# Cross attention of a decoder layer: another order for the eight users of one PSUM bank

**Profile.** One profiled execution on the slowest core, in us unless ns is written; L12 is line 12 of the kernel. 1 busy time (PEld: TensorE's weight loads), 2 busy tenths in 40 slices (PEclk: granted clock), 3 DMA queues, 4 the chain that ended last, 5 costly groups with the idle time before them and its releaser, 6 DMA issues. The chain is left out here.

```text
span 1748.9 us, 46425 instructions
## 1 busy us (share of the span) xinstructions
PE 1558.6 (89%) x17664; PEld 1188.6 (68%) x17664; DVE 1126.7 (64%) x2617; ACT 901.1 (52%) x2175; POOL 757.3 (43%) x916
## 2 busy tenths in 40 slices
PE   4899999996999999999999999848999999999991
PEld 2577777774466666666666666527888888898891
DVE  5566666664878888778877888843444444444443
ACT  2345544544466666666666666633444444444444
POOL 6334334431676555776577657630212212212212
PEclk9899999998799999999999999978999999999996
DMA  6666666653554555555555455347767767767745
GB/s 179 184 183 193 187 190 184 188 161 70 158 155 135 141 141 137 157 153 141 140 162 152 140 140 159 112 146 259 270 230 250 273 227 253 276 220 259 276 136 178
DMA packets 205509, 318.93 MB, mean 182 GB/s; under 512 B 61000, under 2 KB 174056, under 8 KB 205288
## 3 DMA queue, kind: packets, MB, share of 16 engines
q1 hardware_dynamic: 182696, 248.71, 47.0%
q0 software_dynamic: 21504, 66.19, 12.6%
q10 hardware_dynamic: 1088, 1.07, 0.2%
HBM read 224.52 MB, written 91.03 MB: 180 GB/s over the span
## 5 line engine op out<-in xcount | busy, mean ns | idle before, releaser
L1169 DVE TENSOR_REDUCE cross_mx<-cross_bank_max 112x2 f32<-112x750 f32 x512 | 460.4, 932 | 118.7 <-PE cross_bank_max L1286 116.7
L988 ACT ACTIVATE cross_probs<-cross_bank_score 125x448 f32<-125x448 f32 x768 | 406.5, 545 | 237.5 <-PE cross_bank_score L1276 234.8
L1460 POOL DMA_INDIRECT acc<-experts_y,experts_dest_i x64 | 99.6, 1556 | 439.2 <-ACT experts_y L1497 369.4
L1276 PE MATMUL cross_bank_score<-cqst,ckst 97*125 97x448 f16 x768 | 282.0, 369 | 5.3 <-ACT cross_probs L988 2.4
L1537 DVE TENSOR_TENSOR experts_hid<-experts_bank_h,experts_gated 128x256 f32<-128x256 f32 (+1 forms) x288 | 113.6, 395 | 259.5 <-ACT experts_gated L1486 256.4
L1286 PE MATMUL cross_bank_max<-ckst,cqst 96*112 96x375 f16 x1024 | 256.6, 333 | 18.2 <-DVE cross_mx L1169 13.9
L1569 PE MATMUL experts_bank_h<-experts_x_hi,experts_w_more 128*128 128x256 f16 (+1 forms) x1536 | 234.0, 264 | 0.0
L1302 PE MATMUL cross_bank_out<-cross_probs,cross_val 125*32 125x112 f32 x6144 | 200.7, 263 | 0.1
L1569 PE MATMUL experts_bank_h<-experts_x_lo,experts_w_more 128*128 128x256 f16 (+1 forms) x768 | 196.3, 264 | 0.0
L1486 ACT ACTIVATE experts_gated<-experts_bank_h 128x256 f32<-128x256 f32 (+1 forms) x288 | 103.7, 360 | 164.8 <-PE experts_bank_h L1569 160.7
L1286 PEld LDWEIGHTS cross_bank_max<-ckst,cqst 96*112 96x112 f16 x1024 | 128.6, 133 | 77.9 <-DVE cross_mx L1169 29.0
(11 more groups left out here) (241 smaller groups left out, 3038.8 us busy)
## 6 DMA issues: line engine op xcount, KB each, us to landing
experts_w_more<-w_halves SPq DMA_DIRECT2D x24, 3072.0 KB, 12.1
w<-w_halves SPq DMA_DIRECT2D x12, 3072.0 KB, 12.6
cross_ew<-in_experts POOLq DMA_DIRECT2D x32, 768.0 KB, 5.2
w_halves<-cross_ew_half POOLq DMA_DIRECT2D x32, 768.0 KB
ckst<-cross_k SPq DMA_DIRECT2D x96, 187.5 KB
cross_v<-front_v SPq DMA_DIRECT2D x24, 531.2 KB
cross_val<-cross_v SPq DMA_DIRECT2D x32, 398.4 KB
front_src<-in_ctx_t SPq DMA_DIRECT2D x24, 500.0 KB, 8.9
```

Of the source, the lines that this page charges most:

```text
L988: nc.scalar.activation(probs[:, e % PROBS], bank_score[e % 2][0:SC, 0:4 * T], ACT.Exp, scale=CROSS_SCALE).then_inc(probs_ready, 1)
L1169: nc.vector.tensor_reduce(mx[:, b % nb, 2 * n:2 * n + 2], bank_max[n % 2][0:T, :, 0:S], AX.X, ALU.max).then_inc(max_read, 1)
L1276: nc.tensor.matmul(bank_score[e % 2][0:SC, 0:pair_w], kst[:, p, g, k * SC:(k + 1) * SC], qst[:, p, g, :], start=True, stop=True).then_inc( ...
```

**Starting point.**

- time before, median of 3 runs: 1753.63 us (1750.42 to 1756.35)
- profiled execution, its own time: 1750.65 us
- its span: 1748.9 us
- PE busy: 1558.6 us (89%)
- DVE busy: 1126.7 us (64%)
- ACT busy: 901.1 us (52%)
- POOL busy: 757.3 us (43%)
- PE, DVE, ACT busy of 100 us of cross attention (800 to 900 us): 93.0, 83.3, 66.1 us

**Reference program.**

```python
q = query @ qw.T + qb; k = key @ kw.T + kb; v = value @ vw.T + vb      # 16 heads of 16
q1, q2 = q[..., :8], q[..., 8:];  k1, k2 = k[..., :8], k[..., 8:]
a1 = softmax(einsum('bhtd,bhsd->bhts', q1, k1) / sqrt(8))
a2 = softmax(einsum('bhtd,bhsd->bhts', q2, k2) / sqrt(8))
out = einsum('bhts,bhsd->bhtd', a1 - lam * a2, v) * (1 - LAMBDA_INIT)
x = layernorm(x + out.transpose(0, 2, 1, 3).reshape(B, T, D) @ out_proj_weight.T + out_proj_bias)
scores = x.reshape(-1, 256) @ gate_w.T                                 # then top 2 of 8 experts
```

**Modification.** The steps are put in the order turn, row1, score, out1, heads, row0, proj, out0, where it was score, row1, out1, heads, proj, row0, out0, turn. The turned LayerNorm output moves from slot 22 of one turn to slot 0 of the next, and the gate scores from slot 0 to slot 5 of the same turn. The turned maxima of half 0 come in slot 14, ahead of the projection in slot 15, where the projection was in 13 and they in 15. out1, heads and out0 are each a slot later. The statistics are aggregated in slot 17 and the LayerNorm applied in slot 22 (15 and 20 before), the operations of the routing start five slots later, and the load of `x_in` is issued behind the row of half 0.

```diff
--- before.py
+++ after.py
@@ -660,13 +660,14 @@
 GROUPS, CHUNKS = UNITS // 4, S // SC
 PARTS = GROUPS * CHUNKS
 CROSS_SCALE = 1.0 / (DH // 2) ** 0.5
-STEP_AT = {"score": (0, -2), "row1": (3, 0), "out1": (7, -1), "heads": (11, -1), "proj": (13, -1),
-           "row0": (15, 1), "out0": (18, 0), "turn": (22, -1)}
-READ_AT = {"score": (1, -2), "row1": (4, 0), "out1": (8, -1), "heads": (12, -1), "proj": (14, -1),
-           "row0": (16, 1), "out0": (19, 0), "turn": (23, -1)}
+STEP_AT = {"turn": (0, -2), "row1": (3, 0), "score": (5, -2), "out1": (8, -1), "heads": (12, -1),
+           "row0": (14, 1), "proj": (15, -1), "out0": (19, 0)}
+READ_AT = {"turn": (1, -2), "row1": (4, 0), "score": (6, -2), "out1": (9, -1), "heads": (13, -1),
+           "row0": (15, 1), "proj": (16, -1), "out0": (20, 0)}
 EVACUATE_AT = ((14, 0), (2, -1))
-AGGREGATE_AT, NORMALISE_AT = 15, 20
-RANK_AT = 5
+AGGREGATE_AT, NORMALISE_AT = 17, 22
+RANK_AT = 6
+ROUTE_FROM, WEIGH_AT, PLACE_FROM = 7, 16, PARTS + 6
 LAMBDA_AT = ((0, 4), (0, 5), (0, 6))
 ROUTE_GROUPS = ((0, 8), (8, 16), (16, 24), (24, 28), (28, 30), (30, 32))
 ROUTE_MOST = 8
@@ -835,8 +836,10 @@
                         load_cross(sp, b, cross_k, cross_q, kst, qst, loaded[p])
                     sp.dma_start(val[:, p, 0:CHUNKS * VROW].rearrange("p (c n) -> p c n", c=CHUNKS),
                                  cross_v.rearrange("(b c p) n -> p b c n", c=CHUNKS, p=SC)[:, b]).then_inc(val_loaded[p], 16)
+
+                def load_x(b):
                     wait(sp, x_bias_ready, b - nb + 1)
-                    sp.dma_start(x_in[:, p], x1[bass.ts(b, T), :]).then_inc(x_loaded[p], 16)
+                    sp.dma_start(x_in[:, b % nb], x1[bass.ts(b, T), :]).then_inc(x_loaded[b % nb], 16)
 
                 def row(b, h):
                     p = b % nb
@@ -851,6 +854,8 @@
                         load(c + lead + 1)
                     if on(c + 1):
                         row(c + 1, 0)
+                    if on(c + lead + 1):
+                        load_x(c + lead + 1)
                     if on(c - 1):
                         b = c - 1
                         wait(sp, y_ready, b + 1)
@@ -999,12 +1004,12 @@
                         if (c, e) == LAMBDA_AT[1]:
                             wait(act, lam_ready, 2)
                             nc.scalar.activation(lam[:, 2:4], lam[:, 0:2], ACT.Exp).then_inc(lam_ready, 1)
-                        for name in ("row1", "heads", "row0", "turn", "score"):
+                        for name in ("row1", "score", "heads", "row0", "turn"):
                             at, lag = READ_AT[name]
                             if at == e and on(c + lag):
                                 step_read(c + lag, name)
                         n = ended_group(c - 1)
-                        if e == 11 and n is not None:
+                        if e == WEIGH_AT and n is not None:
                             size = ROUTE_GROUPS[n][1] - ROUTE_GROUPS[n][0]
                             wait(act, gap_ready, n + 1)
                             wait(act, route_ops, ROUTE_OPS * n)
@@ -1184,12 +1189,10 @@
                             nc.vector.tensor_tensor(r[:, p], bank[0:T, 0:D], x_bias[:, p], ALU.add).then_inc(read["proj"], 1)
                             wait(dve, read["proj"], b + 1)
                             nc.vector.bn_stats(stats[:, p], r[:, p]).then_inc(stats_ready, 1)
-                        n = ended_group(c - 1)
-                        if n is not None:
-                            route(n, e)
-                        n = ended_group(c - 2)
-                        if n is not None:
-                            route(n, PARTS + e)
+                        for turn in (1, 2):
+                            n, at = ended_group(c - turn), e + PARTS * (turn - 1)
+                            if n is not None:
+                                route(n, at - ROUTE_FROM + 2 if at < PLACE_FROM else at - PLACE_FROM + PARTS + 5)
 
                 counted = [0]
```

**Outcome.** Change in run time: +0.99%.

The changed kernel takes 1772.54 us (median of 9, 1765.97 to 1782.79) and the kernel before 1756.22 us in the same comparison (median of 10): ratio 1.0099, 95% interval 1.0077 to 1.0120, slower by about 17 us. The profiled execution has a span of 1768.8 us, against 1748.9 us. The experts and the last LayerNorm begin and end alike, only later: the last copy of turned heads starts at 1177.1 us, at 1157.3 us before, so the whole difference of 19.8 us between the two profiled executions arises ahead of it.

A forecast was written before the change was run, and what follows sets the result against it. It took TensorE's in-order waits in cross attention as the bound: 0.65 - 0.3 - 0.15 = +0.2 us a turn, times 32, about +6 us. It predicted 1759 us, range 1745 to 1771.

The forecast's parts named there:

- The cost that was named: At out0's read between two reductions: next turn's first maxima wait 1.0 us, 0.65 us a turn lost.
- The two gains that were named: At out1 and heads 0.3 us a turn gained; at row0 and the projection 0.15 us a turn gained.
- The step that failed: Over cross attention: +0.2 us a turn times 32, about +6 us; routing, first and last turns add nothing sizeable.
- The other side that was named: Before the next turn's maxima: idle time absorbs the new wait, 0.4 us a turn saved, 1741 us; faster given 0.27.

**Why the prediction had the direction and not the size.**

**The main cause.** The loss comes from out0, the turned output of half 0, standing one slot later. Its normalisation on VectorE, 1.16 us, then comes between the reductions of the row maxima of slots 20 and 21 instead of into a slot that has none. The first row maxima of the next turn, in TensorE's order ahead of all else but its scores, wait for the second of those reductions: in most ordinary turns they wait 0.9 to 1.1 us, in the turns with routing up to 2.4 us. With out0 alone put back, its issue to slot 18 and its read to slot 19, the kernel took 1751.86 us, ratio 0.9986 to the kernel before, so the whole loss was gone. With out0 alone moved a slot later in the kernel before it took 1793.59 us, ratio 1.0232, though there TensorE waited for the shared bank ahead of the turned LayerNorm output and not for the maxima.

**The cost that was named.** The prediction said that VectorE's read of out0 comes to stand between two reductions and costs 0.65 us a turn, by the time that the same sequence took elsewhere in the kernel before. That mechanism holds: the maxima started 4.29 us after out0, where 4.21 us were read off, and from slot 16 to behind slot 0 of the next turn TensorE took 0.7 us longer, with the step of the gate scores, which left this stretch, allowed for. It placed out0's issue in a slot that ends a group of three; that is the slot of its read, 20, and the issue stands in 19.

**The two gains that were named.** At out1 and heads, the turned output of half 1 and the turned heads, 0.3 us a turn was expected. From the start of out1 to behind heads and the maxima of slot 12 the undisturbed turn is 0.30 us shorter, with the slot that left this stretch allowed for. At row0 and the projection 0.15 us was expected: the wait of 0.85 us ahead of the turned maxima became a wait of the projection of 0.68 us for ScalarE's copy, and the stretch is 0.12 us shorter. In the undisturbed turn the sum of the three was close: +0.2 us was expected and +0.3 us came (21.8 against 21.5 us).

**The step that failed.** The sum took that turn times 32 and put routing at nothing. Three pairs of routing turns grew by 10.4 us, over half of the 19.8 us between the two profiled executions. Routing operations of VectorE stand in the very slots where the normalisation now delays the reduction, and GpSimd holds them there: two that took 0.33 us in the kernel before took 1.30 us, the second ending with a subtraction of GpSimd. TensorE stood 2.39 us, and after it the granted clock was 0.50 for 6 us, with the pair of maxima at 0.85 us instead of 0.50. Where GpSimd's subtraction met such an operation, in two of the three, TensorE's wait was 2.35 and 2.39 us, and in the third, where only a cast of GpSimd met it (0.63 us), it was 1.54 us. With out0 put back the three pairs take 46.1, 45.9 and 46.1 us, against 48.3, 49.5 and 47.4, though the routing stands in the same slots: the length of the wait, not the later routing by itself, made most of it.

**How much of it is the clock** was not shown by an experiment. Five matmuls whose result nobody reads, put into the wait, kept the clock up at these three places and made those turns 5.3 us shorter, but drops came elsewhere and the time was 1773.48 us, no less than the changed kernel's. The executions give an estimate. By their mean granted clocks the changed kernel spent 142 us at the lower level and the kernel before 123 us (medians of 11 and 16 executions). Among the executions of the changed kernel alone, the slowest had 44 us more of it than the fastest (0.952 against 0.964) and a span 18 us longer, 0.4 us for each. By that rate the 19 us more are worth about 8 us, half of the loss. This is an estimate, as longer waits and drops come together.

**A second step that was not seen.** The ordinary turn was treated as one kind. It has two: in some, GpSimd's work holds an operation of VectorE that reads two operands. These turns went from 21.7 to 22.1 us, 0.4 us instead of 0.2. GpSimd's work starts with the aggregated statistics, which the change put two slots later, so it meets other operations than before. With out0 put back the undisturbed turns take 21.3 us (21.5 before) and the disturbed ones 22.1 us (21.7 before), and over the profiled execution these two about cancel. The same showed when VectorE's read of out0 alone went behind the reduction of slot 21: the wait before the maxima vanished, and the kernel took 1764.19 us, 8 us less than the changed one, where 37 us less were expected. In its disturbed turns heads waited 0.78 us for an operation that GpSimd had held. In three kernels with GpSimd's work rearranged the holding moved and did not end, so GpSimd's exact share in the loss stays open; the changed order was 15.5 us slower than the unchanged one there too, and with out0 put back it was level with it (2 us less, within the noise).

**A third that nobody had named.** The scores at the start of a turn wait for the load of row0, the turned maxima of half 0. In the changed order that load is issued closer behind the long loads of the next batch. Once in the changed kernel it was issued at 963.21 and landed at 972.11; TensorE waited 1.68 us, a half-clock stretch followed, and the turn took 24.7 us, 2.6 us more than its partner before. With out0 put back two turns have this wait, 1.79 and 1.84 us, and take 24.8 and 25.0 us, 5 us more than before together. This and the routing pairs, 3.3 us more, are why the order without its bad slot gains nothing, although its last four turns are 4.8 us shorter. No run here moved that load alone.

The kernel before also measured 1756.22 us over ten executions, where the prediction started from 1753.63 us of three; that is 2.6 us of the miss.

The Trainium skill, in SBUF — State Buffer, section "Who interferes with whom", says that a VectorE instruction with two SBUF inputs contends with a GpSimd instruction that reads SBUF and that a `tensor_reduce` never does. The trace agrees for GpSimd's additions, subtractions and casts: with out0 put back a 0.18 us operation took 1.13 us until GpSimd's addition ended, and all of the reductions of the row maxima took 0.90 to 0.94 us. It does not agree for GpSimd's multiplication by a constant with 32-bit output: in the kernel before 36 such operations of VectorE began inside one and none came out longer (0.18 and 0.29 us); here the measurement decides.

**The other side that was named**, that the new wait would be absorbed, 0.4 us a turn saved and 1741 us, did not come: the wait stood in full. The best undisturbed turns of any order tried are 0.2 us shorter than before (21.3 against 21.5 us), with out0 put back or read later.

**What to carry to other kernels.**

When steps are moved between slots of a loop with double-buffered banks, look at what the neighbouring slots hold: 1.2 us of work behind one reduction left no new wait where the next slot had none, and made TensorE wait 0.9 to 1.1 us a turn where it had one that the next turn needs. Sum the turn per kind of turn: the rare ones, with extra work in the same slots, cost over half here. When an order moves what starts a third engine, look at what that engine will meet, and when it moves a small load, look at what stands ahead of it in the queue. And look where the profiled execution stands among the others: one trace here was the fastest of seven and 10 us under the median.

**What the runs showed of the hardware.**

- In the changed kernel, between 470 and 1170 us, TensorE had six waits of over 1.5 us (1.54, 1.68, 1.83, 2.17, 2.35, 2.39 us), and at or behind five of them, not behind that of 2.17 us, the granted clock was 0.50 (1.2 GHz) for 3.4 to 6.8 us; the waits of 1.07 us, turn after turn, had no drop behind them. In the kernel before with out0 alone a slot later drops did come behind waits of 1.08, 1.09, 1.30 and 1.40 us, so the length of a wait alone doesn't tell. The Trainium skill, in TensorE: Matmul & The Clock Gate, section "What's actually happening", says that a gate sets this clock by how busy the engine has been lately and knows two states; the granted clocks of 1.00 and 0.50 agree.
- GpSimd's cast of 0.61 us, its addition of 0.74 us, its subtraction of 1.21 us and its constant multiplication with 16-bit output each held a two-operand operation of VectorE to about their own end: 0.70 instead of 0.29 us, 1.13 instead of 0.18 us, 1.17 instead of 0.22 us, 0.65 instead of 0.18 us. Its constant multiplication with 32-bit output held none in the kernel before.
- A load of one row that the changed kernel issued behind long loads in the same queue took 7.5 to 8.9 us to land where TensorE waited for it; issued ahead of such loads, 1.6 us in many turns.
